# Attention on TensorE: the head sums' products move from behind the maxima to between scores and maxima

**Profiler page.** One profiled execution on the slowest core, in us unless ns is written; L12 is line 12 of the kernel. 1 busy time (PEld: TensorE's weight loads), 2 busy tenths in 40 slices (PEclk: granted clock), 3 DMA queues, 4 the chain that ended last, 5 costly groups with the idle time before them and its releaser, 6 DMA issues.

```text
span 712.3 us, 14765 instructions
## 1 busy us (share of the span) xinstructions
PE 674.7 (95%) x5431; PEld 373.1 (52%) x5439; DVE 528.2 (74%) x839; ACT 421.2 (59%) x770; POOL 66.1 (9%) x83
## 2 busy tenths in 40 slices
PE   8999997799999999998988999999999988799997
PEld 5888884243333333334753333333334346589997
DVE  5767677788888888815558988888888534688784
ACT  4535452477777777781423677777777844346663
POOL 3212132000000000000000000000000014210000
PEclk9999999999999999999999999999999998899999
DMA  6368999575757574089211465656562020024430
GB/s 214 126 223 190 225 305 165 71 109 71 106 75 104 75 104 75 2 202 252 43 45 30 61 98 81 97 83 97 82 93 29 2 89 0 1 90 160 159 123 16
DMA packets 52584, 74.33 MB, mean 104 GB/s; under 512 B 15422, under 2 KB 41670, under 8 KB 49542
## 3 DMA queue, kind: packets, MB, share of 16 engines
q1 hardware_dynamic: 51948, 72.53, 48.9%
q10 hardware_dynamic: 576, 0.98, 1.0%
HBM read 59.67 MB, written 13.24 MB: 102 GB/s over the span
## 4 chain that ended last, share of the span: by engine, by line
PE 83%; DVE 8%; DMA 4%; ACT 3%; issue 1%; ACTq 1%; SPq 0%; DVEq 0%
PE psum L1378 81%; DVE mx L1070 2%; DMA f_w<-k_parts 2%; ACT pbuf L741 1%; PE psum L1402 1%; DMA arena<-in_ctx 1%; DMA k_parts<-arena 1%; DVE route L1290 1%; DVE x L1154 1%; DVE stats L940 0%; ACTq L900 0%; ACT hT L676 0%; ACTq L905 0%; PE psum L1436 0%; DVE y L969 0%
## 5 line engine op out<-in xcount | busy, mean ns | idle before, releaser
L741 ACT ACTIVATE pbuf<-psum 128x512 f32<-128x512 f32 x512 | 277.9, 595 | 109.8 <-PE psum L1378 109.0
L1070 DVE TENSOR_REDUCE mx<-psum 128x1 f32<-128x1024 f32 x256 | 306.2, 1222 | 38.9 <-PE psum L1378 36.5
L1378 PE MATMUL psum<-pbuf,vst 128*17 128x256 f32 x2048 | 163.3, 387 | 0.3 <-ACT pbuf L741 0.3
L1378 PE MATMUL psum<-qst,arena 98*128 98x256 bf16 x1024 | 160.7, 277 | 2.9 <-DVE qst L1096 1.3
L1378 PEld LDWEIGHTS psum<-qst,arena 98*128 98x128 bf16 x1024 | 68.8, 97 | 132.1 <-ACT pbuf L741 98.3
L1378 PE MATMUL psum<-arena,qst 64*128 64x512 bf16 (+1 forms) x272 | 102.5, 389 | 8.4 <-DVE mx L1070 4.4
L1378 PE MATMUL psum<-f_w,w_kv 64*128 64x512 bf16 x240 | 93.1, 390 | 0.0
L1378 PEld LDWEIGHTS psum<-pbuf,vst 128*17 128x17 f32 x2048 | 36.1, 95 | 47.1 <-issue 42.3
L622 POOL COPY vst<-values 128x512 f32<-128x512 f32 (+1 forms) x32 | 19.7, 617 | 428.0 <-PE psum L1378 428.0
L1378 PEld LDWEIGHTS psum<-arena,qst 64*128 64x128 bf16 (+1 forms) x272 | 24.9, 93 | 62.7 <-issue 55.9
L1378 PE MATMUL psum<-warm_in 128*128 128x512 bf16 x118 | 33.6, 412 | 2.1 <-POOL warm_in L592 1.4
(11 more groups left out here) (204 smaller groups left out, 917.4 us busy)
## 6 DMA issues: line engine op xcount, KB each, us to landing
arena<-k_parts SPq DMA_DIRECT2D x186, 128.0 KB, 4.8
k_parts<-arena SPq DMA_DIRECT2D x16, 768.0 KB, 4.3
f_w<-k_parts SPq DMA_DIRECT2D x108, 64.0 KB, 5.4
arena<-in_ctx SPq DMA_DIRECT2D x8, 512.0 KB, 5.5
expert_raw<-in_L_ffn_gate_w SPq DMA_DIRECT2D x4, 512.0 KB, 4.1
expert_raw<-in_L_ffn_up_w SPq DMA_DIRECT2D x4, 512.0 KB, 5.0
expert_raw<-in_L_ffn_down_w SPq DMA_DIRECT2D x4, 512.0 KB, 5.9
pbuf<-in_L_ffn_gate_w SPq DMA_DIRECT2D x4, 512.0 KB, 4.0
```

The costliest lines, as they stand in the source:

```text
L741: nc.scalar.activation(pbuf[:, g % NBUF, n % 2 * BANK:(n % 2 + 1) * BANK], bank(n % 2), ACT.Exp, scale=SCALE).then_inc(probs, 1)
L1070: nc.vector.tensor_reduce(mx[:, u % 2, n:n + 1], psum[:, b:b + 2, :].rearrange("p b n -> p (b n)"), AX.X, ALU.max).then_inc(max_part, 1)
L1378: return nc.tensor.matmul(o, lhsT, rhs, start=start, stop=stop, **k)
```

**Starting point.**

| | before |
|---|---|
| median of three runs | 711.73 us (707.87 to 712.98) |
| profiled execution's own time | 714.04 us |
| span of the profile | 712.3 us |
| TensorE busy (PE) | 674.7 us, 95% |
| VectorE busy (DVE) | 528.2 us, 74% |
| ScalarE busy (ACT) | 421.2 us, 59% |
| chain that ended last, by engine | PE 83%, DVE 8%, DMA 4%, ACT 3% |
| VectorE's reductions of maxima | x256, 306.2 us, idle before them 38.9 us, of which 36.5 us waiting for PE |

**Task.**

```python
def _L0_xattn_ref(query, key, value, Wq, Wk, Wv, Wo, bo):
    q = (query @ Wq).reshape(b, nq, H, HD).transpose(0, 2, 1, 3)
    k = (key @ Wk).reshape(b, nk, H, HD).transpose(0, 2, 1, 3)
    v = (value @ Wv).reshape(b, nk, H, HD).transpose(0, 2, 1, 3)
    attn = jnp.einsum('bhqd,bhkd->bhqk', q, k) * SCALE
    attn = jax.nn.softmax(attn, axis=-1)
    x = jnp.einsum('bhqk,bhkd->bhqd', attn, v)
    x = x.transpose(0, 2, 1, 3).reshape(b, nq, H * HD)
    return x @ Wo + bo
...
x = x + _L0_xattn_ref(_layernorm(x, axis=-1), ctx_1024, ctx_1024, ...)
...
x = x + _L1_xattn_ref(_layernorm(x, axis=-1), ctx_1024, ctx_1024, ...)
```

**Modification.** In the group with the head sums (g == 2), TensorE's order goes from scores, maxima, head sums, mix to scores, head sums, maxima, mix. No instruction, wait, buffer or bank is added or taken away, and the other engines' programs stay as they are.

```diff
@@ -1586,12 +1586,12 @@
                             score(layer, it, u, 2 * (g + 1) + i)
                         elif left >= 1:
                             score(layer, *ahead[1], i)
+                    if g == 2 and not first:
+                        total(H * layer + head - 1)
                     for n in (1 + 2 * g, 2 + 2 * g) if first and g < 4 else (AHEAD + g,):
                         d, k = 1 + n // NMAX, n % NMAX
                         if left >= d:
                             maxima(layer, *ahead[d], k)
-                    if g == 2 and not first:
-                        total(H * layer + head - 1)
                     if g == 5 and left >= 1:
                         shift(layer, *ahead[1])
                     mix(layer, it, u, g)
```

**Outcome.** The edit saved 0.63% of the run time.

The changed kernel takes 706.93 us (median, 704.96 to 710.28) against 711.88 us of the kernel before in the same session (707.87 to 714.8), 15 executions each: ratio 0.9937, 95% interval 0.9917 to 0.9957, which is 3.1 to 5.9 us less. The forecast was 711.1 us, range 707.8 to 714.5.

A forecast was written before the change was run, and what follows sets the result against it. The prediction took TensorE to bound the attention loop, the reordering itself to cost nothing and VectorE's delay to vanish in waits; a seam gain of 0.02 us per head over 30 heads gave 711.7 - 0.6 = 711.1 us, range 707.8 to 714.5.

The forecast's parts named there:

- TensorE bounds the kernel: Inside the attention loop: TensorE is the limit, as the chain that ended last is 83% TensorE.
- products follow each other without a gap: TensorE in the attention loop: a group's cost is that of its scores 0.55, maxima 0.32 and mix about 0.55 us.
- The change removes and adds nothing: TensorE's group with head sums: the same four sum products run 0.32 us earlier, that group's maxima 0.55 us later.
- the mix behind both starts where it did: TensorE's group with head sums: swapping sums and maxima leaves the start of the following mix unchanged.
- the waiting takes up nearly all of the delay: VectorE: reduction begins near 256.05, not 255.50; a 0.48 us wait absorbs most, the remaining 0.1 us ends in the next wait.
- The slower way that was priced at 719 us: VectorE, 74% busy, delays four maxima products per head by some 0.25 us, 7.5 us in all; slower by over 1%: 0.05.
- The term for the seams: TensorE's weight loads at swapped products: -0.1 to +0.1 us per head, at most 3 us either way, leaning to 0.02 gain.
- It counted 30 heads: Attention loops of two layers: the reordering was taken to act on 30 heads, at 0.02 us gain per head.

**Why the prediction was wrong.**

Each head is worked through in 8 groups of products on TensorE: scores, maxima, mix. One group of each head also has the head sums. "The loops" are the two loops over the heads, one per cross attention, from the first copy of a head's result to the last.

The main cause of the 5 us is that the head sums no longer stand as a form of their own between two others. TensorE's scores and head sums use the whole array, the maxima two halves of 64 rows, the mix narrow tiles of 17 columns. Where one form follows itself, the next weight load starts while the last product runs; where the form changes behind scores, maxima or mix, the weight loads stand idle for 0.21 to 0.42 us first, about until the products ahead have ended. Behind the maxima the sums' first load stood idle for 0.23 us in each of 28 heads; behind the scores it does not. With the sums between maxima and mix they cost 0.55 us, from the start of their first load to the start of the mix's. Beside the scores they cost about 0.35 us. At 0.19 us (a group of 1.97 us became one of 1.78 us) that is 5.3 us over 28 heads, and the two loops over the heads became 5.4 us shorter (353.7 to 348.3 us), of a measured 706.93 us against 711.88 us.

The proof is by form and not by place. With the order of before, the maxima of that one group were made products over 96 rows of the whole array: the sums, still behind the maxima, then cost 0.35 us (group 1.89 us, against 1.54 us for such a group without sums), and the loops were 2.3 us shorter, although such maxima themselves cost the group 0.11 us more. The Trainium skill says the same in "TensorEngine Tiling (Array Packing)", Key Properties: "Changing tiling mode (not just tile) drains the TensorE". The trace agrees in part, with idle times of 0.21 to 0.42 us ahead of the first load after a change behind scores, maxima or mix, and none between scores and sums. Behind the sums a change shows no idle time: their four loads take 0.52 us together, and the next form's load starts 0.02 to 0.03 us after the last of them. The changes at the sums and at the maxima were varied by runs; those around the mix were only read.

Step by step:

- "TensorE bounds the kernel" in the loop, and "products follow each other without a gap". TensorE did bound it, and this is why a saving on it went into the time whole. But "without a gap" was read from matmul rows, which overlap by their modelled ends. The rows of the weight loads show the gap: 0.23 us of idle time ahead of the sums' first load.
- "The change removes and adds nothing", and "the mix behind both starts where it did". This is the step that failed. It added up scores, maxima, sums and mix as blocks of fixed length (0.55, 0.32, 0.55, 0.55 us), but the mix starts 0.19 us sooner. The sums' 0.55 us held a cost of the neighbourhood: a further change of form, with a first load that has nothing to hide behind (below: a bare load). With the sums behind the mix and ahead of the scores they cost about 0.45 us (loops 2.5 us shorter). The lengths of the loads fit both sizes: beside the scores it is the sums' own first load of 0.19 us that is no longer bare, and behind the mix it is that of the scores, 0.10 us. That the size of the gain is the length of this load is an estimate from these two numbers; no run varied the length of a load.
- VectorE's reduction of the maxima comes later, and "the waiting takes up nearly all of the delay". Right: the wait before that reduction grew from 0.20 to 0.55 us, the wait of 0.48 us before the next one vanished, and TensorE's weight loads in the middle of the two loops show no wait for VectorE, which would be one for a bank. The slower way that was priced at 719 us did not come.
- The term for the seams, where one kind of product follows another: "between -0.1 and +0.1 us per head", with a lean to 0.02 us of gain. This is the term of the sum that was too small: it measured 0.19 us of gain, beyond the stated bound, and the bound was a guess with no row behind it. The mechanism was named in half. That the sums' first load may hide behind the scores was right; that it had hidden behind the maxima before was not, as it stood idle for 0.23 us there. It also put the loss on the maxima's loads behind short products; no loss is seen, they started 0.02 us after the sums' last load had ended.
- It counted 30 heads; there are 28. The last head of a layer has no maxima, so its order is the same in both kernels.

The trace of before held the answer. In the last head of the first layer no maxima stand between scores and sums, and its weight loads read:

```profile
313.47 0.11 PEld L1378 LDWEIGHTS psum<-qst,arena 98*128 98x128 bf16 x2 [0.23 <-ACT pbuf L741]
313.59 0.53 PEld L1378 LDWEIGHTS psum<-sel,osb 128*128 128x128 f32 x4
314.15 0.13 PEld L1378 LDWEIGHTS psum<-pbuf,vst 128*17 128x17 f32 x8
```

There is no idle time ahead of the sums, where each of the 28 heads with maxima there showed 0.23 us. The mixes of three groups in a row begin at 311.34, 312.57 and 314.15 us, so the group without sums takes 1.23 us and the one with sums 1.58 us: the sums cost 0.35 us there. A saving near 0.2 us for each head could have been read from this, and 28 x 0.19 us would have given 706.4 us.

Two other explanations fell. One is that VectorE gains because the maxima come later: with the sums behind the mix the maxima of that group are not later, and half the gain is there; nor do TensorE's weight loads show a wait for VectorE in the middle of the two loops (150 to 305 and 405 to 560 us), before or after. The other is that the sums must separate scores and maxima: with the sums between the two halves of the scores, scores again run straight into maxima with the wait of 0.21 us, and the loops are 5.5 us shorter all the same. It is the number of form changes and of bare first loads in the sequence that fits all five sequences measured, not which pair is parted.

**What to carry to other kernels.**

Where TensorE bounds a loop, write its products down as a sequence of array forms (whole, row halves, narrow columns) and count the changes; put an occasional product beside its own form, and behind it, so that its first weight load has a product to hide behind. Read the idle times in the rows of the weight loads and not the matmul rows, and look in the kernel before for a place where the new neighbourhood already occurs. A short product's cost is not a constant of that product: here the same four took 0.35, 0.45 or 0.55 us.

**What the hardware showed that was not expected.**

- A change of form costs every group of this loop, with or without sums: idle times of 0.21, 0.23 and 0.42 us on the weight-load side before maxima, mix and scores, in a group of 1.43 us. Part of this is the length of the products ahead, which have to run in any case, so it is not all to be won.
- The advantage of two half-array products side by side is smaller than their busy time suggests. The two take 0.39 us, and two whole-array products one after the other 0.60 us, 0.21 us more; but the group takes 1.43 us with the first and 1.54 us with the second, only 0.11 us more. One change of form is then gone, and with it a bare load of 0.09 us, which would be most of the difference.
- "TensorE: Matmul & The Clock Gate" in the Trainium skill, Part 3, What overlaps and what doesn't, says that a weight load overlaps products in flight only when the row group differs; under The mechanism, in the same part, it adds a load into the background weight buffer. Here loads of the same rows ran ahead: the sums' first load began at 253.37 while the scores' last product had yet to end, 0.11 us ahead of the sums' first product. So the first sentence taken alone does not hold, and the measurement decides: on this kernel whole-array loads do run ahead of products in flight.
